# The end of a decoder's front stage: routing, pad clearing, overflow plan and shared-network units at other places in the order

### What is the reference?

```python
x = _layernorm(x + _L0_attn_ref(x, w_qkv, w_gates, w_out))
x = _layernorm(x + _L0_xattn_ref(x, k, bias, context, context, 8))
x = _layernorm(x + _L0_ffn_ref(x, wg_router, w_gate, w_up, w_down, ws_gate, ws_up, ws_down))
...
scores = jax.nn.softmax(x2d @ wg_router.T, axis=-1)
topk_w, topk_idx = jax.lax.top_k(scores, TOP_K)                # 6 of 32
topk_w = topk_w / (jnp.sum(topk_w, axis=-1, keepdims=True) + 1e-20)
pos = jnp.cumsum(oh, axis=0) - 1                               # place in the expert's queue
C = CAP_FACTOR * (T * TOP_K // E)                              # 768 places
...
sh = jax.nn.silu(x2d @ ws_gate) * (x2d @ ws_up) @ ws_down      # shared network
```

### What does the change do?

The last three groups get their own steps for routing: for the third from last, finding places, weighing and making rows stand two steps later and the scatters one; for the second from last all stand one or two steps earlier; and for the last the copies of rows stand three and two steps ahead of their tags. The reading of places from PSUM becomes a function of its own, and the sorting of choices goes one step behind the marking in every group. The clearing of gaps (VectorE) and pads (GpSimd) in the expert weights' tiles, and the loads of three experts' weights that wait for it, go from n = 129 to n = 153, with a semaphore for the pads. Two shared-network units go from the steps up to 151 to the steps 155 and 156. The plan is cut into four parts at n = 164, 166, 168 and 169, where it was one block at n = 162. SyncE reads the plan ahead of the last expert's weights and no longer ahead of the first block of rows.

```diff
@@ -263,12 +263,11 @@
         return min(GB + max(n - 1, 0) // 2, PIECES)
 
 
-    def after_places(n, at):
+    def routed(n, at, third_last, second_last):
 
         g = in_frame(n, at, 3)
-        if n == last_places:
-            return G - 1
-        return g if g != G - 1 else None
+        return {last_places: G - 1, G * H + third_last: G - 3, (G + 1) * H + second_last: G - 2}.get(
+            n, g if g is not None and g < G - 3 else None)
 
     def in_frame(n, at, back):
 
@@ -281,13 +280,14 @@
         more = range(NFB * (g + 1), min(NFB * (g + 2), G * NFB))
         units += [("gate_up", n) for n in more[0:1]] + [("down", g)] + [("gate_up", n) for n in more[1:]]
     last_places = (G + 2) * H + 1
-    spread = ([NIT + n for n in (2, 3, 5)] + [NIT + 8 + n for n in (0, 1, 3, 4, 5, 7, 8, 9, 11, 12, 13, 15)]
-              + [NIT + 24 + n for n in (0, 1, 2)] + [last_places - 1] + [last_places + n for n in range(13)])
+    spread = ([NIT + n for n in (2, 3, 5)] + [NIT + 8 + n for n in (0, 2, 3, 5, 6, 8, 9, 11, 12, 14)]
+              + [NIT + 24 + n for n in (0, 1, 2, 3, 4)] + [last_places - 1] + [last_places + n for n in range(13)])
     assert len(spread) == len(units) == 4 * G
     units_at = {}
     for n, unit in zip(spread, units):
         units_at.setdefault(n, []).append(unit)
     END = NIT + 3 * H + 4
+    zeroes_at = NIT + 25
 
 
     x2T_loads_at = {}
@@ -386,7 +386,7 @@
                     load_x2T(g)
                 sp.wait_ge(x2_stored, 16 * (G - 2))
                 sp.dma_start(base[:, 0:(G - 2) * GB, :], x2_kept[:, 0:(G - 2) * GB, :]).then_inc(base_loaded[0], 16)
-            if n == NIT + 1:
+            if n == zeroes_at:
                 sp.wait_ge(weights.gaps_zeroed, 1)
                 for w in range(NW - 1):
                     weights.load(sp, w, w, weights.loaded[w])
@@ -860,8 +860,14 @@
                     .then_inc(wo_lo_ready, 1)
             for at in range(GB * TOP_K):
                 g = in_frame(n, (8 + at) % H, 3 + (8 + at) // H)
-                if g is not None:
+                if g is not None and g < G - 3:
                     scatter(g, *divmod(at, TOP_K))
+                if n == G * H + 9 + at:
+                    scatter(G - 3, *divmod(at, TOP_K))
+                if n == (G + 1) * H + 6 + at:
+                    scatter(G - 2, *divmod(at, TOP_K))
+                if n == (G + 2) * H + 6 + at:
+                    scatter(G - 1, *divmod(at, TOP_K))
             g = in_frame(n, 6, 1)
             if g is not None:
                 pool.wait_ge(x1_ready, g + 1)
@@ -939,6 +945,8 @@
             g = in_frame(n, 0, 3)
             if g is not None:
                 mark(g)
+            g = in_frame(n, 1, 3)
+            if g is not None:
                 sort_choices(g)
             g = in_frame(n, 2, 1)
             if g is not None:
@@ -955,16 +963,23 @@
                     last = dve.tensor_scalar(x1[:, b, :], x1[:, b, :], agg1[:, b, 0:1], rstd1[:, b:b + 1],
                                              ALU.subtract, ALU.mult)
                 last.then_inc(x1_ready, 1)
-            g = after_places(n, 3)
+            g = routed(n, 3, 3, 2)
+            if g is not None:
+                read_places(g)
+            g = routed(n, 3, 5, 2)
             if g is not None:
                 find_places(g)
-            g = after_places(n, 5)
+            g = routed(n, 5, 7, 3)
             if g is not None:
                 weigh(g)
             for b in range(GB):
-                g = after_places(n, 6 + b)
+                g = routed(n, 6 + b, 8 + b, 4 + b)
+                if n == last_places - 3 + b:
+                    copy_x2(G - 1, b)
+                if g is not None and g < G - 1:
+                    copy_x2(g, b)
                 if g is not None:
-                    make_rows(g, b)
+                    tag_rows(g, b)
             g = in_frame(n, 9, 2)
             if g is not None:
                 dve.wait_ge(total_ready, g + 1)
@@ -984,8 +999,14 @@
             g = in_frame(n, 13, -1)
             if g is not None and g >= 1:
                 gates(g)
-            if n == last_places + 1:
-                make_plan()
+            if n == last_places + 3:
+                count_extras()
+            if n == last_places + 5:
+                list_extras()
+            if n == last_places + 7:
+                name_extras()
+            if n == last_places + 8:
+                finish_plan()
             w = (n - last_places - 4) / 2
             if w in range(weights.AHEAD):
                 dve.wait_ge(weights.hi_split, 2 * int(w) + 2)
@@ -1060,7 +1081,7 @@
             step(dve.reciprocal(top_sum[:], top_sum[:]))
             step(dve.tensor_tensor(tags[:, seqs, :, 0], top_p[:], over_choices(top_sum[:]), ALU.mult))
 
-        def find_places(g):
+        def read_places(g):
 
             dve.wait_ge(places_in_psum, g + 1)
             for b in range(GB):
@@ -1068,8 +1089,10 @@
                 step(dve.tensor_tensor(before[:, at + 1, :], before[:, at, :], places_sum[:, 1, b, :], ALU.add))
             dve.tensor_tensor(place[:], places_sum[:, 0], before[:, g * GB:(g + 1) * GB, :], ALU.add)\
                .then_inc(places_read, 1)
+
+        def find_places(g):
+
             dve.wait_ge(places_read, g + 1)
-
             step(dve.tensor_scalar(over[:], place[:], float(CAP), float(FAR), ALU.is_ge, ALU.mult))
             step(dve.tensor_tensor(place[:], place[:], over[:], ALU.add))
             step(dve.tensor_tensor(place[:], place[:], queue_start[:].unsqueeze(1).broadcast_to([P, GB, E]), ALU.add))
@@ -1082,29 +1105,41 @@
                     dve.wait_ge(rows_scattered[b], 16 * TOP_K * (g - 1))
             step(dve.tensor_copy(place_i[:, g % 2], place_k[:]))
 
-        def make_rows(g, b):
+        def copy_x2(g, b):
             if g >= 1:
                 dve.wait_ge(rows_scattered[b], 16 * TOP_K * g)
             dve.wait_ge(x2_ready, g + 1)
             dve.tensor_copy(rows[b][:, :, 0:D], x2_b[:, b, :].unsqueeze(1).broadcast_to([P, TOP_K, D]))
+
+        def tag_rows(g, b):
             dve.tensor_copy(rows[b][:, :, D:W], tags[:, g * GB + b]).then_inc(rows_ready[b], 1)
 
-        def make_plan():
-
-            table, named = (toeplitz[0:1, n].rearrange("p h l -> p (h l)").rearrange("p (j e) -> p j e", j=E) for n in range(2))
-            n_extra = counts_sum[:, E - 1:E]
+        table, named = (toeplitz[0:1, n].rearrange("p h l -> p (h l)").rearrange("p (j e) -> p j e", j=E) for n in range(2))
+        n_extra = counts_sum[:, E - 1:E]
+
+        def count_extras():
+
             step(dve.tensor_scalar(counts[:], before[0:1, B, :], float(2 * BLOCK), None, ALU.is_gt))
             step(dve.tensor_tensor_scan(counts_sum[:], one_row[:], counts[:], 0.0, ALU.mult, ALU.add))
             step(dve.tensor_tensor(counts[:], counts[:], counts_sum[:], ALU.mult))
             step(dve.tensor_scalar(counts[:], counts[:], -1.0, None, ALU.add))
+
+        def list_extras():
+
             step(dve.tensor_tensor(table, counts[:].unsqueeze(1).broadcast_to([1, E, E]),
                                    expert_no[0:1, :].unsqueeze(2).broadcast_to([1, E, E]), ALU.is_equal))
             step(dve.tensor_tensor(named, table, expert_no[0:1, :].unsqueeze(1).broadcast_to([1, E, E]), ALU.mult))
+
+        def name_extras():
+
             step(dve.memset(listed[:], 0.0))
             step(dve.tensor_reduce(listed[:, EXPERT, 0:E], named, AX.X, ALU.add))
             step(dve.tensor_scalar(is_last[:], place_no[:], n_extra, float(E - 1), ALU.is_equal, ALU.mult))
             step(dve.tensor_tensor(listed[:, EXPERT, :], listed[:, EXPERT, :], is_last[:], ALU.add))
             step(dve.tensor_scalar(is_extra[:], place_no[:], n_extra, None, ALU.is_lt))
+
+        def finish_plan():
+
             step(dve.tensor_scalar(listed[:, ROW_A, :], is_extra[:], float(2 * BLOCK), None, ALU.mult))
             step(dve.scalar_tensor_tensor(out=listed[:, ROW_A, :], in0=listed[:, EXPERT, :], scalar=float(CAP),
                                           in1=listed[:, ROW_A, :], op0=ALU.mult, op1=ALU.add))
@@ -1245,7 +1280,7 @@
         self.loaded = [s.sem(f"weights_loaded{n}") for n in range(NW)]
 
         self.hi_split, self.lo_split, self.down_lo_split = (s.sem(n) for n in ("hi_split", "lo_split", "down_lo_split"))
-        self.gaps_zeroed = s.sem("gaps_zeroed")
+        self.gaps_zeroed, self.pads_zeroed = s.sem("gaps_zeroed"), s.sem("pads_zeroed")
 
     def zero_gaps(self, dve, zeros):
 
@@ -1260,7 +1295,8 @@
 
         pad = self.HALF - self.FT
         for part in [t[:, k, :, self.FT:self.HALF] for parts in self.tail for t in parts for k in range(t.shape[1])]:
-            pool.tensor_copy(part, zeros[:, 0:2 * pad].rearrange("p (a c) -> p a c", a=2))
+            last = pool.tensor_copy(part, zeros[:, 0:2 * pad].rearrange("p (a c) -> p a c", a=2))
+        last.then_inc(self.pads_zeroed, 1)
 
     def load(self, sp, w, e, loaded):
         F = P + self.FT
@@ -1423,8 +1459,6 @@
 
```

(8 more changed lines are left out.)

### Where does the old version spend its time?

The page is one execution under the profiler, slowest core; times in us unless marked ns, Lnnn a source line. Parts: engine busy times, 40 slices in busy tenths (PEclk is TensorE's granted clock), DMA queues, the critical chain, the costliest instruction groups (busy, mean ns, idle before and its releaser), DMA issues.

```text
span 1100.5 us, 22120 instructions
## 1 busy us (share of the span) xinstructions
PE 997.0 (91%) x7234; PEld 926.2 (84%) x7234; DVE 705.7 (64%) x1919; ACT 605.2 (55%) x1528; POOL 573.5 (52%) x694
## 2 busy tenths in 40 slices
PE   5999899999999999999999997788799999999725
PEld 4889899989989999999999996676599999999712
DVE  3444345546746746846856856676478888888655
ACT  4555544554554554554554554123179999999703
POOL 2233344444565565565565567544547777777510
PEclk9899999999999999999999998898899999999958
DMA  5879665565465532232223128223347667766692
GB/s 164 213 195 229 175 168 167 155 178 168 150 194 192 172 116 87 68 97 87 68 88 96 58 81 300 81 92 116 121 129 211 202 200 223 206 201 200 187 353 92
DMA packets 160545, 172.72 MB, mean 157 GB/s; under 512 B 13893, under 2 KB 147884, under 8 KB 160304
## 3 DMA queue, kind: packets, MB, share of 16 engines
q1 hardware_dynamic: 149680, 146.00, 46.3%
q0 software_dynamic: 10752, 25.29, 6.2%
HBM read 100.42 MB, written 77.11 MB: 161 GB/s over the span
## 4 chain that ended last, share of the span: by engine, by line
PE 35%; issue 28%; POOL 22%; DVE 6%; DMA 6%; ACT 2%; SPq 0%; POOLq 0%; ACTq 0%; DVEq 0%
POOL fr_wo_lo L859 6%; POOL fr_pairs L834 6%; POOL queues L842 5%; POOL fr_probs L850 4%; DMA fr_wo_raw<-in_L_attn_w_out_dram 3%; PE ex_ps_gate L1490 2%; PE ex_ps_gate L1494 2%; PE ex_ps_gate L1489 2%; PE ex_ps_rowsT L1478 2%; DMA ex_slot<-results 2%; PE ex_ps_up L1489 1%; PE ex_ps_out L1526 1%; PE ex_ps_out L1531 1%; PE ex_ps_up L1490 1%; PE ex_ps_out L1532 1%
## 5 line engine op out<-in xcount | busy, mean ns | idle before, releaser
L850 POOL TENSOR_TENSOR fr_probs<-fr_probs,fr_causal 128x256 f32<-128x256 f32 x128 | 100.3, 783 | 322.8 <-ACT fr_probs L788 322.8
L784 ACT ACTIVATE fr_capped<-fr_ps_s 128x256 f32<-128x256 f32 x128 | 49.2, 384 | 221.0 <-PE fr_ps_s L655 221.0
L1635 POOL DMA_INDIRECT results<-ex_out,ex_number x128 | 138.1, 1079 | 56.3 <-DVE ex_number L1691 34.1
L1166 DVE TENSOR_TENSOR fr_oT_lo<-fr_ps_oT,fr_oT_hi 128x256 fp32r<-128x256 f32 x128 | 54.3, 424 | 136.9 <-ACT fr_oT_hi L778 135.3
L842 POOL DMA_INDIRECT queues<-fr_rows,fr_place_i x96 | 100.2, 1044 | 34.5 <-issue 18.2
L859 POOL TENSOR_TENSOR fr_wo_lo<-fr_wo_raw,fr_wo_hi 128x256 fp32r<-128x256 f32 x128 | 93.1, 727 | 8.3 <-ACT fr_wo_hi L793 8.3
L834 POOL TENSOR_TENSOR fr_pairs<-fr_vT,fr_cT 128x256 f32<-128x256 f32 x128 | 82.1, 642 | 26.9 <-PE fr_ps_y L637 25.0
L636 PE MATMUL fr_ps_y<-fr_pairs,fr_toeplitz 128*128 128x256 f32 x256 | 80.3, 395 | 11.8 <-DVE fr_weighted L1178 9.2
L53 PE MATMUL fr_ps_acc<-fr_wo_hi,fr_oT_hi 128*128 128x256 f32 x256 | 83.4, 326 | 7.3 <-DVE fr_oT_lo L1166 5.1
L655 PE MATMUL fr_ps_s<-fr_qT,fr_kT 128*128 128x128 f32 x512 | 79.8, 279 | 4.4 <-ACT fr_qT L775 2.9
L53 PE MATMUL fr_ps_k<-fr_xT_hi,at_w_hi 128*128 128x256 f32 x256 | 82.6, 323 | 0.0
(11 more groups left out here) (287 smaller groups left out, 3436.0 us busy)
## 6 DMA issues: line engine op xcount, KB each, us to landing
queues<-filler SPq DMA_DIRECT2D x48, 516.0 KB, 6.2
ex_rows<-queues SPq DMA_DIRECT2D x64, 258.0 KB, 3.2
fr_wo_raw<-in_L_attn_w_out_dram SPq DMA_DIRECT2D x128, 128.0 KB, 2.1
fr_toeplitz<-padded_kernels SPq DMA_DIRECT2D x32, 512.0 KB, 4.7
results<-zero_row SPq DMA_DIRECT2D x24, 512.0 KB, 4.3
ex_slot<-results SPq DMA_DIRECT2D x4, 2048.0 KB, 17.8
ew_gate_up<-in_L_ffn_w_gate_dram SPq DMA_DIRECT2D x33, 176.0 KB
ew_gate_up<-in_L_ffn_w_up_dram SPq DMA_DIRECT2D x33, 176.0 KB
```

The costliest lines, as they stand in the source:

```text
L850: pool.tensor_tensor(half, half, causal[:].unsqueeze(1).broadcast_to([P, GB, N]), ALU.mult)\
L1166: dve.tensor_tensor(oT_lo[:], ps_oT[:, 0:T], oT_hi[:].bitcast(F32), ALU.subtract)\
L1635: pool.indirect_dma_start(results, bass.IndirectOffsetOnAxis(ap=number[t.out_slot][:, a:a + 1], axis=0), out[t.out_slot][a][:], None, boun ...
```

### What were the times without the change?

| | |
|---|---|
| time, median of 3 (lowest to highest) | 1096.84 us (1095.75 to 1098.44) |
| profiled execution: its own time, its span | 1102.2 us, 1100.5 us |
| busy: TensorE, VectorE, ScalarE, GpSimd | 91%, 64%, 55%, 52% |
| first mark of the last groups (n = 128) | 671.5 us |
| last group's sum before its second norm (n = 153) | 747.67 us |
| last group's first router matmul (n = 159) | 756.61 us |
| first transposes of the expert stage | 801.10 us |
| load of a block of rows for the expert stage, to landing | 3.2 us |
| gate-and-up unit, first half of four matmuls | 2.05 us at 778.81 us, 1.03 us at 786.08 us |

### Faster or slower?

New time over old: 0.9848, so faster.

The changed kernel takes 1080.32 us (median of 4, 1079.45 to 1082.82) against 1097.64 us before: ratio 0.9848, 95% interval 0.9827 to 0.987, so 17.3 us are won by the medians. The prediction was 1087 us between 1081 and 1094: the direction was right, the size too small, and the median lies 0.7 us under the range.

A forecast was written before the change was run, and what follows sets the result against it. The last group's rows were taken as the limit: of about 15 us on TensorE, 8 us plus copies ahead and earlier y steps gave about 11 us, less 1 us for slow matmuls: 10 us, so 1087 us, between 1081 and 1094 us.

The forecast's parts named there:

- The three waits and the slow matmuls: TensorE between 671 and 801 us: stalls of 5.10, 3.60 and 5.97 us give 3 + 3.5 + 5 us, slow matmuls 3 to 4 us.
- The plan, 8 us until the last rows stop TensorE: Before the expert stage: without moving the routing, it could start at about 793 instead of 801.1 us, when last rows land.
- The limit by the last group's rows: Before the expert stage: rows ready at about 770.4 us, scatters ending at 787.5 us and a 3.2 us load limit the gain.
- the copies ahead: Last group's routing: copying rows ahead takes two copies of 0.95 us off the chain to the expert stage.
- the last steps of the convolution end sooner: The y steps end some 5 us sooner, with two units fewer and the clearing gone; 1 to 2 us of this was counted.
- Slow matmuls after a new wait for rows: At the expert stage's start: 1 us taken off the 11 us by which it moves.
- The sorting, 1.2 us at n = 128: First TensorE stall, of 5.10 us: taking sorting out of it saves about 1.2 us.
- The way to the other side: Before the expert stage: late normed rows and VectorE held by copies end scatters some 12 us later, 1101 us; slower: chance 0.08.

### Why was the prediction right in direction and too small?

The main cause is the order of work on VectorE. Where a piece of side work stood on VectorE ahead of a tile that TensorE waited for, TensorE stood, and ran its next matmuls slowly. The largest such piece was the plan of overflow blocks: cutting it alone in the kernel before gave 7.6 us of the 17.3 us (1090.66 against 1098.28 us), and with it put back as one block the changed kernel took 1090.34 us, 8.5 us more by the ratios to the kernel before and 10 us more by the medians. The sorting of choices came next, 6 to 7.5 us when it was put back beside the marking (1087.72 us). Then came the two shared-network units, which stand in TensorE's order, 6 to 7 us when they were put back (1087.25 us, some 3.5 us of interval each way). Putting back the routing of the last three groups (1080.9 us) or the clearing of pads (1081.26 us) moved nothing. The single costs add up to more than 17.3 us; they were measured one at a time, and several share the same stretches.

**The three waits and the slow matmuls, about 15 us on TensorE alone: the sum nearly right, by luck.** The prediction counted 11.5 us of waits and 3 to 4 us of slow matmuls. From the marking at n = 128 (VectorE's table of which token chose which expert) to the expert stage the trace shows 14.3 us less, but as 6.3 us of idle time and 8.0 us of faster matmuls. The three waits did shrink by 11 us, but others grew, as one of 2.49 us that is new. Before, the granted clock was 0.63 from 752.3 to 758.6 us and 0.68 from 778.8 to 788.0 us, with waits of 3.60 and 5.97 us ahead of those stretches; a shared unit's four matmuls took 2.05 us there and 1.03 us at full clock, the two levels of 1.2 and 2.4 GHz. After, the places that answer to them have 1.00, with 0.84 between them behind the wait of 2.49 us. The Trainium skill, "TensorE: Matmul & The Clock Gate", Part 1, says that "the default state is throttled, and activity releases the throttle"; the trace agrees as far as the halved speed after the waits goes. Of the 8.0 us, 4.1 us belong to these stretches; the other 3.9 us lie ahead of 752.3 us before and 739.0 us after, where the clock went from 0.92 to 0.98.

**The plan, 8 us until the last rows stop TensorE: right in size, not in what ends it.** The plan cut alone gave 7.6 us, but the rows did not stop TensorE: asked for at 783.02 us, they were there at about 786.2 us by the load of 3.2 us of the table of before, and TensorE came to them at 788.37 us.

**The limit by the last group's rows: this is the step that failed.** The prediction let the chain of these rows (logits, routing, scatters, load) move by 3 us only, 1.9 us for the copies ahead and 1 to 2 us of some 5 us by which the last steps of the convolution end sooner, made it the limit, and so cut 15 us to 11 and then 10. The chain moved by 7.9 us, and it limited nothing. VectorE, GpSimd and SyncE before:

```profile
758.56 0.22 DVE L1014 COPY fr_logits<-fr_ps_misc 128x64 f32<-128x64 f32 x1 [4.93 <-PE fr_ps_misc L548]
770.35 1.00 POOL L842 DMA_INDIRECT queues<-fr_rows,fr_place_i  x1 [10.30 <-DVE fr_rows L1090]
790.56 0.90 SPq L1405 DMA_DIRECT2D ex_rows<-queues  x2
```

Measured from the marking, which starts at 671.43 us before and at 662.88 us after, the last scatter went from 115.1 to 108.5 us, 6.5 us sooner. 4.5 us of it are earlier logits (87.1 to 82.6 us after the marking), 1.5 us are a shorter series of scatters (17.2 to 15.7 us), and only 0.6 us come between the logits and the first scatter, where the copies ahead were to save 1.9 us. Another 1.4 us come behind the last scatter: SyncE asked for the first rows 4.0 us after that scatter's start and now does so 2.7 us after it, as in every kernel here that reads the plan late (2.6 to 3.1 us); the prediction has no term for this. After the change the first block of rows is asked for at 774.10 us and lands 2.7 us later, 1.4 us ahead of TensorE's transposes at 778.24 us; the second lands at about 778.4 us, just as TensorE comes to it. So TensorE's own chain sets the start, 14.3 us sooner and not 11, and in none of the eight profiles does TensorE wait for these first rows.

**Slow matmuls after a new wait for rows, 1 us: did not come.** There is no such wait; the clock is 1.00 from 756 us up to the expert stage.

**The sorting, 1.2 us at n = 128: counted once, and moved in every group.** This is the second term that was wrong. The five attention frames (16 heads each) that hold a sorting got shorter by 0.56 to 0.61 us each (the first from 83.45 to 82.85 us), 3.0 us in all, and with the sorting alone put back the first was at 83.46 us again. The diff shows that the sorting moves for all groups, and the sum left seven of them out.

The difference between the predicted gain of 10 us and the measured 17.3 us is thus 3.0 us of frames, 3.3 us of a start that moved by 14.3 and not 11 us, and 1 us of slow matmuls that were taken off.

**The way to the other side: seen, and small.** The prediction named a slower kernel, in which VectorE is held by copies that wait for scatters. It is indeed held, for 1.99 us; with the units put back it was 5.65 us. The clearing, now ahead of the last sum, costs there about what it saves earlier. The 1101 us given for this way do not follow from its own numbers: 12 us on top of 1087 us are 1099 us.

### What carries over to other kernels?

On an engine that runs in order, long side work belongs in pieces behind the tiles that others wait for, even when its sum stays the same; the price of a wait is the idle time and the slow matmuls behind it. In the profiles before and after, the second was the larger (8.0 against 6.3 us), but the split is not fixed: with the routing put back, the stretch from the logits of n = 128 to the expert stage was as long as in the changed kernel to 0.2 us, with 2.8 us more of busy and 2.6 us less of idle time. When a second chain is named as the limit of a gain, what the change does for that chain has to be summed with the same care: here it moved by 7.9 us and not by 3. And a step that moves "in every group" is counted in every frame.

### What was not expected of the hardware?

Over half of the gain behind n = 128 (8.0 of 14.3 us) is the same matmuls taking less busy time, with the granted clock at 1.00 where it was 0.63 and 0.68 and at 0.98 where it was 0.92, though the waits that went were of no more than 6 us each. And two profiles of kernels with the same order up to n = 160 (the changed one and the one with its plan in one block) differed by 1.3 and 2.2 us in single stretches from n = 128 on, while the attention frames agreed to 0.1 us.
